# Attention value product of a decoder layer: context and probabilities swap their roles on TensorE, and the result is transposed

## Chip, cores and metric

One core of a Trainium2 chip runs the whole kernel. The metric is the device time of one execution in microseconds.

## What is computed

One decoder layer in float32 for x of 4 x 512 x 256, in three residual parts: a state-space mixer, a cross-attention to a context of 1601 rows of 256 per batch row, and a routed feed-forward (8 experts, 2 per token). The change is in the second:

```python
Q = x @ Wq.T + bq;  K = y @ Wk.T + bk;  V = z @ Wv.T + bv      # y = z = ctx
sim = where(mask, -1e9, Q @ K.T)                               # 512 x 1601 per batch row
attn = softmax(sim, axis=-1)
out = attn @ V
return out @ Wo.T + bo
```

The kernel folds Wv and Wo into one matrix `w_vo`, and multiplies the probabilities with the context itself: (exp(sim) @ ctx) @ w_vo, scaled by the inverse row sum at the end.

## The kernel before

The first phase (`mixer_phase`) treats the four batch rows in a pipeline of bodies b = -1 to 4. Body b runs the scan of row b, the input projections of row b+1 and the attention of row b-1. So bodies 1 and 2 hold all three, body 3 has scan and attention, and body 4 the attention of the last row alone. Each body is written out in 64 steps i, on every engine. The scan of a step is: ScalarE computes `da` (L450), GpSimd `u` (L373), VectorE the scan `h` (L611), and TensorE adds h into the PSUM bank `ysum` by a matmul with the identity (L735; in step i it does the one of step i-1). `da` has two buffers: the one of step i waits for scan i-2. `h` has eight. After each 16 steps VectorE reads `ysum` out (L579 and L586, in the third step of the next run of 16), and the ysum matmul that opens the next run waits for it (L733).

The other work is placed into the steps by a table written by hand, `AT`: a number, or a tuple over the four query tiles q of 128 queries. Each engine walks the steps in order, and inside a step in the order of its code, and waits on semaphores. There is no other scheduler.

A query tile takes: scores in four chunks of keys (L856, banks `pa`), VectorE puts them over the mask fill (L593), row maximum (L597), exp on ScalarE (L501), transposes of the probabilities in four groups (L871, `p_turn`) and their copies to `pT` (L512, `p_copy`), the value product in the same four groups (L885, `av`) into `pv[:, 0:256]`, a copy to `attT` on ScalarE (L519, `av_copy`), the projection with `w_vo` into `pv[:, 256:512]` (L893, `out`), and the residual addition on VectorE (L672, `x2`). The product of the next tile waits for that addition. A value group is four chunks of 128 keys, the last group one chunk of 65 rows.

In the value product the context chunk is the stationary operand, in two halves of 128 columns, and the transposed probabilities `pT` move with 128 columns, so the result comes out transposed, as the projection wants it.

In a step, ScalarE's order is: `da`, softplus for the scan, the work for row b+1 (`res_copy` L474 in steps 32, 35, 40, 42; the silus with their table loads in step 44; the softplus of row b+1 in step 56), then attention by q: exp, `p_copy`, `av_copy`. TensorE's order is: ysum, attention by q (score, `p_turn`, `av`, `out`), dt projections, projections for row b+1.

The second phase, the routed feed-forward, starts when all engines are through the first.

Of the kernel before, what the change touches and what calls it, by code (L numbers as in the profile page):

```python
# [31 lines left out]
def decoder_kernel(nc, io, dims):  # L32
# [44 lines left out]
    "p_turn": ((24, 25, 26, 27), (32, 33, 34, 36), (41, 42, 43, 44), (46, 47, 48, 49)),  # L77
    "p_copy": ((26, 27, 28, 29), (34, 35, 36, 38), (43, 44, 45, 46), (48, 49, 50, 51)),
    "av": ((27, 28, 29, 30), (35, 36, 37, 39), (44, 45, 46, 47), (51, 52, 53, 54)),
    "av_copy": (31, 41, 49, 55), "out": (32, 42, 49, 56), "x2": (34, 43, 51, 57),  # L80
    "ln_f_stat": 58, "ln_f_root": 59, "ln_f_norm": 59, "ln_f_turn": 59, "ln_f_copy": 61, "router": 61, "scores": 63,

    "ln_m_stat": 11, "ln_m_root": 12, "ln_m_norm": 13, "ln_m_turn": 13, "ln_m_copy": 16,
# [7 lines left out]
def mixer_phase(nc, io, dims, env, sem, buf):  # L91
# [17 lines left out]
    with ExitStack() as ctx:  # L109
        def sb(name, shape, dt=F32):  # L110
            return buf(ctx, name, shape, dt)

        def ps(name):
# [40 lines left out]
        row_max = sb("row_max", [P, T])  # L154
        row_sum = sb("row_sum", [P, T])
        row_inv = sb("row_inv", [P, T])
        attT = sb("attT", [P, KD, P])
        ln_buf = [(sb(f"ln_stat{i}", [P, T, 6]), sb(f"ln_mv{i}", [P, T, 2]), sb(f"ln_var{i}", [P, T]),
                   sb(f"ln_log{i}", [P, T]), sb(f"ln_r{i}", [P, T]), sb(f"ln_t{i}", [P, T])) for i in range(3)]
# [28 lines left out]
        q_mm, q_ok, c_mm, c_ok, s_mm, fill_ok, inv_ok, pick_ok, max_ok, nmax_ok, exp_ok, rinv_ok = (  # L188
            sem(n) for n in ("q_mm", "q_ok", "c_mm", "c_ok", "s_mm", "fill_ok", "inv_ok", "pick_ok", "max_ok",
                             "nmax_ok", "exp_ok", "rinv_ok"))  # L190
        pt_mm, pt_ok, av_mm, av_ok, o_mm, xc_ok, x2_ok, r_mm, r_ok = (
            sem(n) for n in ("pt_mm", "pt_ok", "av_mm", "av_ok", "o_mm", "xc_ok", "x2_ok", "r_mm", "r_ok"))
        LN = [{k: sem(f"ln{i}_{k}") for k in ("stat", "mv", "var", "log", "r0", "newton", "xn", "tr", "xT")}
              for i in range(3)]
        XNT = (xnT_m, xnT_a, xnT_a)
# [53 lines left out]
        with nc.Block() as block:  # L249
# [158 lines left out]
            def _(act):  # L408
# [28 lines left out]
                def body(b, scan, inp, att_):  # L437
                    when = AT
                    a, m = b - 1, b + 1
                    exp_and_ln()  # L440
                    for i in range(STEPS):
                        j, n = divmod(i, NST)
                        if scan:
                            if i == 0 and not att_:
                                act.wait_ge(a_ok, 1)
                            if n == 0:
                                act.wait_ge(dt_ok, b * KI + j + 1)

                            wait(act, scan_ok, b * STEPS + i - DS + 1)
                            nc.scalar.activation(da[i % DS][:], dt_[:, j % 2, :], ACT.Exp,  # L450
                                                 scale=a_neg[:, j, n:n + 1]).then_inc(da_ok, 1)
                            for k in range(1, KI):
                                if i == when["softplus"][k]:
                                    softplus(b, k)
                        if inp:
                            if i == when["ln_m_root"]:
                                ln_root(act, 0, m)
                            if i == when["ln_m_copy"]:
                                ln_evacuate(act, 0, m)
                            for k in range(KI):  # L460
                                if i == when["tap"][k]:

                                    if not scan:
                                        act.wait_ge(wi_ld, 48)
                                    act.wait_ge(ip_mm, m * KI + k + 1)
                                    nc.scalar.activation(of_row(xs, m, k), CONV_BANKS[k][:], ACT.Identity, bias=b_conv[:, k:k + 1],
                                                         scale=w_conv[:, k, TAPS - 1:TAPS]).then_inc(tap_ok, 1)
                            for k in range(KI):
                                if i == when["res_copy"][k]:
                                    act.wait_ge(res_mm, m * KI + k + 1)  # L470
                                    if att_ and k == 0:

                                        act.wait_ge(yg_ok, b * KI)
                                    nc.scalar.copy(of_row(gate, m, k), RES_BANKS[k][:]).then_inc(res_ev, 1)  # L474
                            if i == when["silu"]:
                                silus(m)
                            if i == when["b_copy"]:
                                act.wait_ge(b_mm, m + 1)
                                if scan:
                                    act.wait_ge(dt_ok, b * KI + KI)  # L480
                                nc.scalar.copy(b_row, pm[0][0:NST, :]).then_inc(b_ev, 1)
                            if i == when["softplus"][0]:
                                if not scan:

                                    act.wait_ge(w_ld, 16 * 6)
                                    nc.scalar.activation(a_neg[:], a_neg[:], ACT.Exp).then_inc(a_exp, 1)
                                softplus(m, 0)
                        if att_:
                            if i == when["ln_a_root"]:
                                ln_root(act, 1, a)  # L490
                            if i == when["ln_a_copy"]:
                                ln_evacuate(act, 1, a)
                            if i == when["query_copy"]:
                                act.wait_ge(q_mm, a * KD + KD)
                                for k in range(KD):
                                    nc.scalar.activation(xnT_a[:, k, :], pa[k][:], ACT.Identity,  # L496
                                                         bias=bq_k[:, k:k + 1]).then_inc(q_ok, 1)
                            for q in range(T):
                                if i == when["exp"][q]:
                                    act.wait_ge(nmax_ok, a * T + q + 1)  # L500
                                    nc.scalar.activation(sim[:, q % 2, :], sim[:, q % 2, :], ACT.Exp,  # L501
                                                         bias=row_max[:, q:q + 1],
                                                         accum_out=row_sum[:, q:q + 1]).then_inc(exp_ok, 1)
                                if i in when["p_copy"][q]:
                                    g = when["p_copy"][q].index(i)
                                    act.wait_ge(pt_mm, a * NPT * T + NPT * q + g + 1)
                                    if q:
                                        act.wait_ge(av_mm, a * T + q)
                                    chunks = min(4, KC - 4 * g)
                                    rows_in = S2_LAST if chunks == 1 else P  # L510
                                    assert g < NPT - 1 or chunks == 1
                                    nc.scalar.copy(pT[0:rows_in, 4 * g:4 * g + chunks, :],  # L512
                                                   pa[g % 2][0:rows_in, 0:chunks * P].rearrange("p (c m) -> p c m", m=P)
                                                   ).then_inc(pt_ok, 1)
                                if i == when["av_copy"][q]:
                                    act.wait_ge(av_mm, a * T + q + 1)
                                    if q:
                                        act.wait_ge(o_mm, a * T + q)
                                    nc.scalar.copy(attT[:], pv[:, 0:D].rearrange("p (k m) -> p k m", k=KD)).then_inc(av_ok, 1)  # L519
                            if i == when["ln_f_root"]:  # L520
                                ln_root(act, 2, a)
                            if i == when["ln_f_copy"]:
                                ln_evacuate(act, 2, a)
# [170 lines left out]
            def _(pe):  # L694
# [115 lines left out]
                def attention(a, i, scan, inp):  # L810
# [31 lines left out]
                    for q in range(T):  # L842
# [31 lines left out]
                        if i in when["av"][q]:  # L874
# [5 lines left out]
                            pe.wait_ge(pt_ok, NPT * (a * T + q) + g + 1)  # L880
                            for c in range(4 * g, min(4 * g + 4, KC)):
                                w = P if c < KC - 1 else S2_LAST

                                for k in range(KD):
                                    last = nc.tensor.matmul(pv[:, k * P:(k + 1) * P], ctx_n[0:w, c, k * P:(k + 1) * P],  # L885
                                                            pT[0:w, c, :], start=c == 0 and k == 0,
                                                            stop=c == KC - 1 and k == KD - 1)
                            if g == NPT - 1:
                                last.then_inc(av_mm, 1)
                        if i == when["out"][q]:  # L890
                            pe.wait_ge(av_ok, a * T + q + 1)
                            for k in range(KD):
                                last = nc.tensor.matmul(pv[:, D:2 * D], attT[:, k, :], w_vo[:, k, :],  # L893
                                                        start=k == 0, stop=k == KD - 1)
# [650 lines left out]
```

## Time and profile before

| | us |
|---|---|
| median of 3 runs | 1221.5 |
| lowest and highest | 1217.8, 1224.59 |
| profiled execution | 1217.78 |
| its span, first to last instruction | 1216.0 |
| TensorE busy | 1012.2 |
| VectorE, GpSimd, ScalarE busy | 676.0, 592.2, 436.8 |
| mean granted clock of TensorE | 0.913 of full speed |

All times of the trace are microseconds from the start of the span. PE is TensorE's matmuls, PEld its weight loads, which overlap them, ACT is ScalarE, DVE is VectorE, POOL is GpSimd. An fp32 matmul shows as two records, a transpose as one. A busy share is a mean over stages that have different limits; where an engine waits, the releaser named is the one whose signal came last.

### The profile page before, as it was taken

What the parts mean: (1) busy time and instruction counts of PE and PEld (TensorE: products, weight loads), DVE (VectorE), ACT (ScalarE), POOL (GpSimd) and SP (SyncE); (2) the same over time, 40 slices, a digit from 0 to 9 for tenths busy, and PEclk for the clock granted to TensorE, in tenths of its full rate; (3) what the DMA queues carried; (4) which work ended last, traced back from release to release, by engine and by line L of the source; (5) the groups of instructions that cost most, each with busy time, mean ns of one, the idle gap of its engine ahead of it and who ended that gap; (6) DMA issues with size and microseconds to landing.
All of it is one profiled execution on the core that took longest, in us unless ns stands there. A gap on an engine that the chain in (4) does not pass through costs nothing. (4 is left out here: it accounts for less than half of the span.)

```text
span 1216.0 us, 15047 instructions
## 1 busy us (share of the span) xinstructions
PE 1012.2 (83%) x4572; PEld 688.7 (57%) x4573; DVE 676.0 (56%) x1097; ACT 436.8 (36%) x811; POOL 592.2 (49%) x481
## 2 busy tenths in 40 slices
PE   5778777899887989987889997797379999999980
PEld 2333224455553535554445565576368989999980
DVE  4287567786446778545876576233653333343333
ACT  2544553353624325453344442032312222322220
POOL 2275565743544556434586453220088833544505
PEclk9889988899988889989889999799579999999995
DMA  9340021000016000004400004000465333311304
GB/s 325 141 157 0 1 87 53 0 14 1 1 68 209 2 7 7 1 1 145 134 0 14 1 1 139 1 14 16 144 221 134 106 106 106 108 41 35 104 27 138
DMA packets 48949, 85.36 MB, mean 70 GB/s; under 512 B 6292, under 2 KB 38696, under 8 KB 46856
## 3 DMA queue, kind: packets, MB, share of 16 engines
q1 hardware_dynamic: 43032, 65.77, 16.2%
q0 software_dynamic: 5872, 19.02, 5.3%
q8 instruction: 24, 0.39, 0.1%
q14 instruction: 21, 0.17, 0.0%
HBM read 65.64 MB, written 14.55 MB: 66 GB/s over the span
## 5 line engine op out<-in xcount | busy, mean ns | idle before, releaser
L373 POOL TENSOR_TENSOR u<-dtx,b_all 128x512 f32<-128x512 f32 x256 | 327.5, 1291 | 271.5 <-DVE h L611 268.6
L611 DVE TENSOR_TENSOR_SCAN h<-da,u 128x512 f32<-128x512 f32 x256 | 308.6, 1217 | 193.6 <-ACT da L450 128.8
L735 PE MATMUL ysum<-h,ident 128*128 128x512 f32 x512 | 282.9, 658 | 75.7 <-DVE dtx L579 44.0
L450 ACT ACTIVATE da<-dt_,a_neg 128x512 f32<-128x512 f32 x256 | 173.9, 688 | 126.3 <-DVE h L611 125.4
L735 PEld LDWEIGHTS ysum<-h,ident 128*128 128x128 f32 x512 | 97.8, 208 | 187.6 <-issue 63.4
L885 PEld LDWEIGHTS pv<-pT,ctx_n 128*128 128x128 f32 (+1 forms) x832 | 104.7, 198 | 24.9 <-issue 21.6
L885 PE MATMUL pv<-pT,ctx_n 128*128 128x128 f32 (+1 forms) x832 | 106.2, 282 | 1.5 <-DVE x_all L672 1.5
L856 PE MATMUL pa<-ctx_t,xnT_a 128*128 128x401 f32 (+1 forms) x256 | 98.7, 514 | 1.9 <-ACT xnT_a L496 1.4
L1330 DVE TENSOR_TENSOR hid<-act_,ps_u 128x352 f32<-128x352 f32 x78 | 40.5, 521 | 85.6 <-ACT act_ L1184 85.6
L1184 ACT ACTIVATE act_<-ps_g 128x352 f32<-128x352 f32 x78 | 36.3, 466 | 103.0 <-PE ps_u L1441 103.0
L1466 PE MATMUL ps_y<-w_hi,hidT_hi 128*128 x234 | 70.6, 302 | 2.7 <-DVE hidT_lo L1344 2.7
L856 PEld LDWEIGHTS pa<-ctx_t,xnT_a 128*128 128x128 f32 x256 | 48.4, 196 | 43.1 <-issue 18.7
L720 PE MATMUL pm<-xnT_m,w_in 128*128 128x512 f32 x128 | 66.7, 650 | 4.5 <-DVE xs L567 2.7
L1466 PE MATMUL ps_y<-w_lo,hidT_hi 128*128 x234 | 66.4, 284 | 0.0
L1466 PE MATMUL ps_y<-w_hi,hidT_lo 128*128 x234 | 66.2, 283 | 0.0
L1143 POOL DMA_INDIRECT tok<-xn_dram,tok_id x39 | 44.1, 1130 | 35.3 <-DVE tok_id L1312 23.7
L593 DVE COPY_PREDICATED sim<-mask,pa 128x401 f32<-128x401 uint8 x64 | 38.2, 598 | 41.4 <-PE pa L856 41.4
L1344 DVE TENSOR_TENSOR hidT_lo<-ps_h,hidT_hi 128x512 fp32r<-128x512 f32 (+2 forms) x117 | 42.1, 415 | 34.1 <-ACT hidT_hi L1189 34.1
L512 ACT COPY pT<-pa 128x512 f32<-128x512 f32 x64 | 31.9, 504 | 79.6 <-PE pa L871 48.3
L1189 ACT CAST hidT_hi<-ps_h 128x512 fp32r<-128x512 f32 x39 | 22.9, 586 | 104.3 <-PE ps_h L1454 104.3
L1117 POOL TENSOR_TENSOR w_lo<-w_raw,w_hi 128x2816 fp32r<-128x2816 f32 (+1 forms) x12 | 58.6, 4883 | 0.0
L1441 PE MATMUL ps_g<-w_hi,tokT_hi 128*128 x156 | 54.3, 348 | 3.8 <-issue 3.7
(213 smaller groups left out, 1703.9 us busy)
## 6 DMA issues: line engine op xcount, KB each, us to landing
b_all<-b_dram SPq DMA_DIRECT2D x16, 1024.0 KB, 4.6
ctx_t<-in_ctxT SPq DMA_DIRECT2D x4, 1601.0 KB
ctx_n<-in_ctx SPq DMA_DIRECT2D x4, 1536.0 KB
ffn_sorted<-yg SPq DMA_DIRECT2D x1, 4992.0 KB, 22.5
ffn_sorted<-y_sb SPq DMA_DIRECT2D x39, 128.0 KB, 1.7
tok_in<-tok SPq DMA_DIRECT2D x35, 128.0 KB
mask<-in_mask SPq DMA_DIRECT2D x16, 200.1 KB, 2.5
w_raw<-in_w1T SPq DMA_DIRECT2D x4, 704.0 KB, 4.4
```

Of the source, the lines that this page charges most:

```text
L373: nc.gpsimd.tensor_tensor(u[:, i % 2, :], dtx[:, j % 2, :], b_all[:, n, :], ALU.mult).then_inc(u_ok, 1)
L450: nc.scalar.activation(da[i % DS][:], dt_[:, j % 2, :], ACT.Exp, scale=a_neg[:, j, n:n + 1]).then_inc(da_ok, 1)
L611: nc.vector.tensor_tensor_scan(h[:, i % HS, :], da[i % DS][:], u[:, i % 2, :], 0.0, ALU.mult, ALU.add).then_inc(scan_ok, 1)
L720: last = nc.tensor.matmul(bank[:], w_in[:, k, j * P:(j + 1) * P], xnT_m[:, k, :], start=k == 0, stop=k == KD - 1)
L735: nc.tensor.matmul(ysum[:], ident[:], h[:, i % HS, :], start=i % NST == 0, stop=i % NST == NST - 1).then_inc(sum_ok, 1)
L856: last = nc.tensor.matmul(pa[c % 2][:, 0:hi - lo], xnT_a[:, k, q * P:(q + 1) * P], ctx_t[:, k, lo:hi], start=k == 0, stop=k == KD - 1)
L885: last = nc.tensor.matmul(pv[:, k * P:(k + 1) * P], ctx_n[0:w, c, k * P:(k + 1) * P], pT[0:w, c, :], start=c == 0 and k == 0, stop=c == KC ...
L1117: nc.gpsimd.tensor_tensor(w_lo[:, p * NW + lo:p * NW + hi], w_raw[:, p, lo:hi], w_hi[:, p * NW + lo:p * NW + hi].bitcast(F32), ALU.subtrac ...
L1143: pool.indirect_dma_start(tok[:, i, :], None, xn3_dram, bass.IndirectOffsetOnAxis(ap=tok_id[:, i:i + 1], axis=0)).then_inc(tok_ld[i // 2 % ...
L1344: nc.vector.tensor_tensor(hidT_lo[0:rows_in, c:c + n, :], bank[0:rows_in, col:col + n * P].rearrange("p (c m) -> p c m", m=P), hidT_hi[0:r ...
L1441: last = nc.tensor.matmul(out[:, 0:HH], x[:, p, k * P:(k + 1) * P], w[:, at(e % 2 * NW + (first + k * HF), HH)], start=k == 0 and n == 0, ...
L1466: last = nc.tensor.matmul(ps_y[:, 0:D], x[0:rows_in, c, :], w[0:rows_in, at(e % 2 * NW + (2 * NGU + c * D), D)], start=c == 0 and n == 0, ...
```

## The change

The two operands of the value product swap: the chunk of `pT` (128 keys by 128 queries) is stationary, and the context chunk moves with all its 256 columns, in one matmul instead of two. The result is then queries by features. ScalarE copies it to a new buffer `att`, TensorE transposes its two halves back into `pv[:, 0:256]`, and ScalarE copies these to `attT`. The projection waits for the second copy (`at_ok`). The table gets places for the transposes and the second copy, and moves `av_copy` for tiles 1 and 2 and `out` for tile 0 by one step.

```diff
-    "av_copy": (31, 41, 49, 55), "out": (32, 42, 49, 56), "x2": (34, 43, 51, 57),
+    "av_copy": (31, 40, 48, 55), "att_turn": (32, 41, 48, 55), "att_copy": (32, 41, 49, 56), "out": (33, 42, 49, 56),
+    "x2": (34, 43, 51, 57),
...
+        att = sb("att", [P, D])
...
                                 if i == when["av_copy"][q]:
                                     act.wait_ge(av_mm, a * T + q + 1)
-                                    if q:
-                                        act.wait_ge(o_mm, a * T + q)
-                                    nc.scalar.copy(attT[:], pv[:, 0:D].rearrange("p (k m) -> p k m", k=KD)).then_inc(av_ok, 1)
+                                    nc.scalar.copy(att[:], pv[:, 0:D]).then_inc(av_ok, 1)
+                                if i == when["att_copy"][q]:
+                                    act.wait_ge(at_mm, a * T + q + 1)
+                                    nc.scalar.copy(attT[:], pv[:, 0:D].rearrange("p (k m) -> p k m", k=KD)).then_inc(at_ok, 1)
...
-                                for k in range(KD):
-                                    last = nc.tensor.matmul(pv[:, k * P:(k + 1) * P], ctx_n[0:w, c, k * P:(k + 1) * P],
-                                                            pT[0:w, c, :], start=c == 0 and k == 0,
-                                                            stop=c == KC - 1 and k == KD - 1)
+                                last = nc.tensor.matmul(pv[:, 0:D], pT[0:w, c, :], ctx_n[0:w, c, :],
+                                                        start=c == 0, stop=c == KC - 1)
                             if g == NPT - 1:
                                 last.then_inc(av_mm, 1)
+                        if i == when["att_turn"][q]:
+                            pe.wait_ge(av_ok, a * T + q + 1)
+                            for k in range(KD):
+                                last = nc.tensor.transpose(pv[:, k * P:(k + 1) * P], att[:, k * P:(k + 1) * P], ident[:])
+                            last.then_inc(at_mm, 1)
                         if i == when["out"][q]:
-                            pe.wait_ge(av_ok, a * T + q + 1)
+                            pe.wait_ge(at_ok, a * T + q + 1)
```

## Rows read from the trace of the kernel before

**Rows 1.** Busy time by stretch: PE, PEld, DVE, ACT, POOL, then clock, DMA share, GB/s
```profile
200.00:415.00 215.00, 188.27 (x676) 108.36 (x674) 137.52 (x196) 87.64 (x149) 106.19 (x83) 0.91 0.13 42
...
856.00:1216.00 360.00, 295.41 (x1986) 281.02 (x1986) 156.76 (x378) 91.83 (x240) 176.50 (x144) 0.90 0.34 107
```
**Rows 2.** Waits in 200 to 415 us: total, times, longest
```profile
PE ysum L735 <- DVE dtx L579: 12.3, 4, 4.4
...
ACT attT L519 <- PE pv L885: 19.1, 3, 10.5
```
**Rows 3.** Groups by line, whole run: busy us, mean ns of one, idle before
```profile
L885 PEld LDWEIGHTS pv<-pT,ctx_n 128*128 128x128 f32 (+1 forms) x832 | 104.7, 198 | 24.9 <-issue 21.6
L885 PE MATMUL pv<-pT,ctx_n 128*128 128x128 f32 (+1 forms) x832 | 106.2, 282 | 1.5 <-DVE x_all L672 1.5
...
L871 PE MATMUL pa<-ident,sim 128*128 128x128 f32 x192 | 29.1, 277 | 1.4 <-DVE sim L593 0.8 <-ACT pT L512 0.5
L822 PE MATMUL pm<-w_out,yg 128*128 128x256 f32 x128 | 28.5, 381 | 1.6 <-DVE yg L586 1.6
```
**Rows 4.** Timeline, body 1, tile 0: start, length, engine, instruction, idle before
```profile
277.69 1.95 PE L885 MATMUL pv<-pT,ctx_n 128*128 128x128 f32 x16
...
279.48 1.51 PE L856 MATMUL pa<-ctx_t,xnT_a 128*128 128x401 f32 x4
...
285.40 0.59 ACT L474 COPY gate<-pm 128x512 f32<-128x512 f32 x1 [2.10 <-PE pm L720]
...
285.88 1.30 ACT L450 ACTIVATE da<-dt_,a_neg 128x512 f32<-128x512 f32 x2
...
286.61 1.22 DVE L611 TENSOR_TENSOR_SCAN h<-da,u 128x512 f32<-128x512 f32 x1 [1.56 <-ACT da L450]
...
287.39 1.02 PE L735 MATMUL ysum<-h,ident 128*128 128x512 f32 x2
...
288.25 1.03 PE L893 MATMUL pv<-w_vo,attT 128*128 128x256 f32 x4
...
288.36 1.82 DVE L597 TENSOR_REDUCE row_max<-sim 128x1 f32<-128x1601 f32 x1
...
290.32 1.22 DVE L611 TENSOR_TENSOR_SCAN h<-da,u 128x512 f32<-128x512 f32 x1
291.46 0.72 DVE L579 SCALAR_TENSOR_TENSOR dtx<-xs,d_skip,ysum 128x512 f32<-128x512 f32 x1
...
292.24 1.13 PE L735 MATMUL ysum<-h,ident 128*128 128x512 f32 x2 [2.52 <-DVE dtx L579]
```
**Rows 5.** Timeline, body 1, tile 1
```profile
316.60 0.37 ACT L519 COPY attT<-pv 128x256 f32<-128x256 f32 x1 [2.33 <-PE pv L885]
316.87 0.70 ACT L450 ACTIVATE da<-dt_,a_neg 128x512 f32<-128x512 f32 x1
...
322.52 0.60 PE L871 MATMUL pa<-ident,sim 128*128 128x128 f32 x4
...
323.64 0.70 ACT L450 ACTIVATE da<-dt_,a_neg 128x512 f32<-128x512 f32 x1
...
324.36 1.28 ACT L431 ACT_TABLE_LOAD   x1
...
331.87 0.47 PE L871 MATMUL pa<-ident,sim 128*65 128x128 f32 x1 [4.42 <-ACT pT L512]
```
**Rows 6.** Timeline, body 3, tile 1
```profile
706.62 1.23 DVE L611 TENSOR_TENSOR_SCAN h<-da,u 128x512 f32<-128x512 f32 x1
```
**Rows 7.** Timeline, body 4, tile 3
```profile
842.78 0.37 ACT L519 COPY attT<-pv 128x256 f32<-128x256 f32 x1 [6.28 <-PE pv L885]
...
843.21 1.13 PE L893 MATMUL pv<-w_vo,attT 128*128 128x256 f32 x4 [0.46 <-ACT attT L519]
```
**Rows 8.** Busy time and granted clock after the tile 0 spot, bodies 1 and 2
```profile
293.60:297.00 3.40, 3.40 (x6) 1.41 (x5) 1.36 (x2) 0.00 (x0) 1.26 (x1) 0.50 0.00 0
...
496.00:500.00 4.00, 4.00 (x14) 1.99 (x15) 2.62 (x3) 0.79 (x2) 1.81 (x2) 1.00 0.00 0
```

More of the change, by code:

```diff
@@ L190, in mixer_phase @@
                              "nmax_ok", "exp_ok", "rinv_ok"))
-        pt_mm, pt_ok, av_mm, av_ok, o_mm, xc_ok, x2_ok, r_mm, r_ok = (
-            sem(n) for n in ("pt_mm", "pt_ok", "av_mm", "av_ok", "o_mm", "xc_ok", "x2_ok", "r_mm", "r_ok"))
+        pt_mm, pt_ok, av_mm, av_ok, at_mm, at_ok, o_mm, xc_ok, x2_ok, r_mm, r_ok = (
+            sem(n) for n in ("pt_mm", "pt_ok", "av_mm", "av_ok", "at_mm", "at_ok", "o_mm", "xc_ok", "x2_ok", "r_mm", "r_ok"))
         LN = [{k: sem(f"ln{i}_{k}") for k in ("stat", "mv", "var", "log", "r0", "newton", "xn", "tr", "xT")}
```

## The prediction

> **What bounds the kernel now.** I read the stages first. The profiled execution took 1217.8 us: a span of 1216.0 us and 1.8 us around it. Two stages matter: up to 856 us the state-space scan of one batch row runs interleaved, in 64 steps, with attention of the row before; the routed feed-forward follows behind a barrier. All edits lie in the first stage, and the feed-forward (360 us, [rows 1]) waits for its end, so the change is worth what it does to the moment near 856 us. In a body with everything in it (200 to 415 us) TensorE is busy 188 of 215 us and no other engine over 138 [rows 1]. But TensorE is not all of the path: the chain runs through it, is handed to ScalarE and VectorE, and comes back. The waits [rows 2] show two places: TensorE waits 12.3 us in such a body for VectorE's dtx (the read-out that ends a run of 16 steps and frees ysum), and ScalarE waits 19.1 us for TensorE in front of the attT copy. Every engine works through its list in order, and ScalarE makes `da`, without which no scan runs. So I looked at the order of time around the attT copies, step by step; a step's number is found by counting `da`, scans and ysum pairs from the body's first.
>
> **The product itself.** Before, a chunk of 128 keys costs four TensorE records (two column halves, and fp32 shows as two records per matmul) of 128 moving columns; after, two of 256. Sixteen query tiles of 13 chunks: 832 records become 416. In steady flow 16 records of 128 columns take 279.48 - 277.69 = 1.79 us, 0.112 us each; the output projection's four 256-column records last 1.03 us, the pair before the next group fixing 0.216 us each once its own 0.38 us latency is taken off: (1.03 - 0.38) / 3 [rows 4]. A chunk: 4 x 0.112 - 2 x 0.216 = 0.015 us, a tile 0.19 us, all 16 tiles 3.1 us. At the half clock both forms take the time of their columns, so a few groups give nothing: I take -2.6. Upper bound from busy time over all groups [rows 3]: 106.2 us now, against 416 x 28.5/128 = 92.6 us at the price of the 256-column w_out records, -13.6. I take the lower: the 13.6 counts cold stretches and group starts of one and not of the other, while the steady rows are like for like. The loads, 104.7 us of busy time [rows 3], are hidden already: each lasts 0.19 us and more, yet records start every 0.112 us.
>
> A rule of the Trainium skill speaks for more ("TensorE: Matmul & The Clock Gate", section Back-to-back issue gap): in a stream of load and matmul pairs the spacing is set by both, about 81 ns at 128 columns and 131 ns at 512. Read between the two, as an estimate, some 98 ns at 256 columns instead of twice 81 would take 0.4 off the product, 42 us, and the sum below would come out at about 1200 us. The trace's 0.112 against 0.108 us per 128 columns does not agree with that here, so the rule is given only the small chance of the third rival.
>
> **What is added on TensorE.** Two transposes per tile. Four of them show 0.60 us [rows 5] with 0.277 for one [rows 3], so 0.108 each, 0.22 us a tile, 3.5 us in all. By throughput alone, then, the change is worth about nothing: +3.5 - 2.6. What decides is the second hand-over: product, copy, transposes, copy, projection, instead of product, copy, projection.
>
> **Tile 0.** Before, ScalarE's attT copy sits in step 31; then come da 32, the gate copy of step 32 (285.40), da 33 and 34 (285.88). After, `att_copy` stands in step 32, after the gate copy and ahead of da 33, and waits for transposes that TensorE issues in the same step 32. TensorE gets there only after its ysum of step 31 (287.39, issued over 0.86 us), at 288.25, where L893 stands now [rows 4]. The transposes end at 288.64, the copy (0.37 us, [rows 5]) at 289.05, da 33 at 289.7. Scan 33, at 286.61 now, starts at 289.7: 3.1 us late. Queued behind it on VectorE are one pick, the 1.82 us maximum, scan 34 and the read-out (291.46), all back to back already, so they move whole; and TensorE's next ysum, step 32, waits for that read-out, at 292.24 now, after 2.52 us idle [rows 4]. It starts at 295.3, and TensorE has nothing else to do, being in order. +3.1 in each of two bodies. In the third (no gate copy) the same count gives +3.0. Sum +9.2. No slack is there to take it up: da 33 is needed at once and the maximum follows at once.
>
> **Tile 1.** Its attT copy moves from step 41 to 40, ahead of da 41; it cannot start before its product ends (316.60), so da 41, which runs ahead of that end now, goes to 316.9. `att_copy` of step 41 then waits for transposes at 322.52 (where L871 stands), ending 322.9; so da 42, at 316.87 now, goes to 323.2 [rows 5]. Scan 42 follows to 325.15, da 44 needs it (two `da` buffers) and moves from 323.64 to 325.5. Behind da 44 stand the activation tables and the silus (324.36), and TensorE now waits 4.42 us for the copy behind these, at 331.87 [rows 5]. All that moves by 1.9 us, in two bodies. In the third body there are no silus; there scan 43 (706.62 now, [rows 6]) follows scan 42, a pick and the maximum, and lands 3.2 us late; TensorE loses some 2.6. Sum +6.4.
>
> **Tiles 2 and 3.** For tile 2 ScalarE gets one 0.37 us copy more between product and the da 50 that the next read-out needs: 3 x 0.35 = +1.0. For tile 3 `att_copy` in step 56 is behind the softplus there, TensorE idles 2 us at `out`, but waits for scan 57 anyway; the copy moves da 57 by 0.3, 0.3 and 0.1: +0.7. **Last body** (attention alone): 4 x 0.22 of transposes; 0.35 where tile 2's turn stands directly behind its copy; and at the end copy, projection (842.78, 843.21, [rows 7]) gain a whole hop, 0.39 + 0.37 + 0.1, less the 0.22 counted: 0.65. Together +1.9.
>
> **The clock.** Before, after idle of 2.52 us at 292.24, the granted clock is 0.50 from 293.6 to 297 (1.2 GHz of 2.4), while the same spot of the next body, at 496 to 500, stays at 1.00 [rows 8]. With idle of 5.6 us there I expect the fall in the second body too: 3.4 us at half rate cost 1.7. The bounds are nothing and 1.7 at each of six places, 10.2.
>
> Sum: 9.2 + 6.4 + 1.0 + 0.7 + 1.9 - 2.6 + 1.7 = +18.3 us on 1217.8, 1236.1. That execution was the quickest of three; against their median of 1221.5 the same sum gives 1239.8, and between the two I put the forecast at 1238. The terms' bounds: with the product at -13.6 and no clock loss +5.6, 1227 on the median; with all clock losses +26.8, 1248.
>
> **Rivals.** (1) The wait is soaked up: TensorE has work in hand and ScalarE's lateness never reaches it. For it: TensorE is the busiest engine, and ScalarE already waits 19.1 us per body at this copy [rows 2]. Against: at 292.24 and 331.87 TensorE does wait for exactly this chain. Left would be 3.5 + 0.65 + 0.35 - 2.6 = +1.9: 1223.4, no change. Chance 0.11.
>
> (2) Much more clock loss than one fall, or one missed wait of the tile 0 kind in tiles 2 or 3 (3 us in three bodies): +27 and more, 1249 or above. Chance 0.04.
>
> (3) The loads do set the pace in the L885 groups, against the steady rows. Halving them would be worth between 13.6 us and half their busy time, 52 us. Against the 20.9 us of the other terms, it makes the kernel faster by over 0.5% from a saving of 27 us, 0.13 us for each of the 208 chunks, which now cost 0.45. Between 15 and 27 us it ends near no change; at 40 us the time is 1202. Chance 0.05, of which 0.03 on the faster side.
>
> The forecast itself: 0.80. Half a per cent, 6.1 us, is about what this kernel's measurement can tell from no change. Adding up: faster 0.04, same 0.12, slower 0.84. The range 1222 to 1249 takes in the forecast's bounds and most of rival 1.
>
> **What would show it.** In the profile after: L885 with 416 records, 0.216 us apart, busy near 93 us; the new transposes x32. ScalarE's waits would carry a new line, attT waiting for the transposes (about 6 us twice per full body), and TensorE's wait for dtx would rise from 12.3 to 15 us or more in each body; idle ahead of the ysum at the tile 0 spot near 5.6 us instead of 2.52; the wait before the silu-delayed transposes near 6 instead of 4.42. The feed-forward stage stays at 360 us. I am wrong if the tile 0 idle doesn't grow, because something ahead of da 33 already waits that long, or if the records of 256 columns come much closer together than 0.216 us.

## The result and the profile after

The changed kernel takes 1237.7 us, the median of 4 runs (1234.46 to 1243.2), against 1222.64 us (4 runs, 1217.8 to 1224.59) for the kernel before: a ratio of 1.0134, 95% interval 1.0083 to 1.0185. It is slower: 15 us between the medians, 16 by the ratio, which weighs all executions. The profiled execution was the longest of the four, 1243.2 us, with a span of 1241.4 us.

The first stage ends with the copy of the router scores. In the kernel before that was

```profile
855.28 0.19 DVE L683 COPY scores<-pv 128x32 f32<-128x32 f32 x1 [5.68 <-PE pv L903]
```

and in the changed kernel

```profile
873.37 0.19 DVE L686 COPY scores<-pv 128x32 f32<-128x32 f32 x1 [5.68 <-PE pv L908]
```

so the stage grew by 18.1 us. The feed-forward takes the rest, 368 us here against 360.7. In the fourteen profiled executions of this study it took between 358 and 369 us with the same code, so the 7 us are not the change's. The shortest (358.2 us, the filler run below) had 68 us in it with the granted clock at 0.50, the two longest (368.7 and 368.9 us) had 85 and 86. Busy time of the changed kernel in a body with everything in it, and in the feed-forward (columns as in [rows 1]):

```profile
200.00:425.00 225.00, 192.20 (x615) 108.93 (x614) 143.15 (x205) 92.46 (x159) 111.93 (x89) 0.94 0.12 40
874.00:1241.00 367.00, 299.37 (x1986) 284.23 (x1986) 156.94 (x378) 91.93 (x240) 176.27 (x144) 0.89 0.33 105
```

**The product**, the groups that answer to [rows 3] (busy us, mean ns of one):

```profile
L886 PE MATMUL pv<-ctx_n,pT 128*128 128x256 f32 x384 | 93.2, 390 | 1.0 <-DVE x_all L675 1.0
...
L825 PE MATMUL pm<-w_out,yg 128*128 128x256 f32 x128 | 28.4, 380 | 1.6 <-DVE yg L589 1.6
...
L898 PE MATMUL pv<-w_vo,attT 128*128 128x256 f32 x64 | 21.4, 466 | 4.0 <-ACT attT L522 3.9
...
L893 PE MATMUL pv<-ident,att 128*128 128x128 f32 x32 | 6.2, 276 | 0.5 <-ACT att L519 0.5
```

The two forms of L886 (the other, of the 65-row chunks, has 9.5 us) are busy 102.7 us against 106.4 (96.6 and 9.8 by form): 3.7 us less for 416 records instead of 832. The transposes add 6.2 us of busy time, group starts included. TensorE's busy time up to the router scores is 717 us, as before. So the 18 us are not work; they are waits.

**The waits** of 200 to 415 us, which answer to [rows 2]:

```profile
PE ysum L738 <- DVE dtx L582: 16.0, 4, 6.2
...
ACT att L519 <- PE pv L886: 27.9, 4, 9.9
...
ACT attT L522 <- PE pv L893: 8.1, 2, 5.4
```

TensorE's wait for the read-out rose from 12.3 to 16.0 us, and ScalarE now waits in front of both copies.

**Tile 0 in body 1**, the answer to [rows 4]:

```profile
287.84 1.02 PE L738 MATMUL ysum<-h,ident 128*128 128x512 f32 x2
...
288.70 0.38 PE L893 MATMUL pv<-ident,att 128*128 128x128 f32 x2
...
289.12 0.37 ACT L522 COPY attT<-pv 128x256 f32<-128x256 f32 x1 [2.69 <-PE pv L893]
289.38 1.31 ACT L452 ACTIVATE da<-dt_,a_neg 128x512 f32<-128x512 f32 x2
290.11 1.22 DVE L614 TENSOR_TENSOR_SCAN h<-da,u 128x512 f32<-128x512 f32 x1 [4.61 <-ACT da L452]
...
291.87 1.82 DVE L600 TENSOR_REDUCE row_max<-sim 128x1 f32<-128x1601 f32 x1
...
293.84 1.22 DVE L614 TENSOR_TENSOR_SCAN h<-da,u 128x512 f32<-128x512 f32 x1
294.98 0.72 DVE L582 SCALAR_TENSOR_TENSOR dtx<-xs,d_skip,ysum 128x512 f32<-128x512 f32 x1
...
295.75 2.07 PE L738 MATMUL ysum<-h,ident 128*128 128x512 f32 x2 [6.24 <-DVE dtx L582]
...
297.62 1.91 PE L898 MATMUL pv<-w_vo,attT 128*128 128x256 f32 x4
```

Read it as a chain. The ysum of step 31 (287.84), the two transposes behind it (288.70), the second copy (289.12), only then da 33 and 34 (289.38), scan 33 (290.11, after 4.61 us of waiting for da), the maximum, scan 34, the read-out, and the ysum of step 32 at 295.75, for which TensorE waited 6.24 us; it was 2.52 us at 292.24 before. One distance tells it without the drift of the clock: from ysum 31 to ysum 32 it is 4.85 us before and 7.92 us after, and within 0.04 us the same in bodies 1, 2 and 3.

**Tile 1 in body 1**, the answer to [rows 5]:

```profile
321.67 0.37 ACT L519 COPY att<-pv 128x256 f32<-128x256 f32 x1 [2.91 <-PE pv L886]
...
327.59 0.38 PE L893 MATMUL pv<-ident,att 128*128 128x128 f32 x2
...
328.01 0.37 ACT L522 COPY attT<-pv 128x256 f32<-128x256 f32 x1 [5.37 <-PE pv L893]
...
328.28 0.70 ACT L452 ACTIVATE da<-dt_,a_neg 128x512 f32<-128x512 f32 x1
...
331.20 1.28 ACT L433 ACT_TABLE_LOAD   x1
...
334.00 1.13 PE L738 MATMUL ysum<-h,ident 128*128 128x512 f32 x2 [1.27 <-DVE h L614]
...
338.71 0.48 PE L874 MATMUL pa<-ident,sim 128*65 128x128 f32 x1 [3.58 <-ACT pT L514]
```

The second copy waits 5.37 us for transposes at 327.59, holds da 42 (328.28) and through it the tables of the silus, 331.20 against 324.36.

| distance, us | before | after |
|---|---|---|
| ysum 31 to 32 (tile 0), bodies 1, 2, 3 | 4.85, 4.85, 4.89 | 7.92, 7.91, 7.91 |
| ysum 32 to 33 (behind it) | 4.81, 3.12, 2.72 | 6.56, 6.86, 4.43 |
| ysum 41 to 44 (tile 1) | 12.59, 12.59, 6.22 | 13.94, 14.05, 8.56 |

Added up: 9.15, 7.20 and 5.15 us, 21.5 together; the other places give 3.4 back.

The middle row is not the clock alone. The table of the change moved `out` of tile 0 by a step: the projection stood ahead of the ysum of step 32 (288.25 in [rows 4]), inside the wait, and now stands behind it (297.62 above), where it costs. With the granted clock at 1.00 the distance 32 to 33 is 3.12 us in the kernel before (body 2) and 3.98 us with the projection in it (the filler run below); in body 3 it is 1.40 and 2.26 us. So 0.86 us per body, 2.6 in all, is the projection, and the rest is the reduced clock: 7.6 us in the changed kernel against 3.0 in the kernel before, 4.6 us more.

### The profile page after: what moved, and what is told of

Its sections match the earlier page's. It is cut to its first block and busy times, and to the rows that moved or that the text cites. A ratio compares the mean times of both kernels' runs of the same rounds, so it can differ in the third digit from the quotient of the medians.

```text
span 1241.4 us, 14283 instructions
## 1 busy us (share of the span) xinstructions
PE 1016.7 (82%) x4188; PEld 680.1 (55%) x4189; DVE 676.6 (55%) x1097; ACT 441.8 (36%) x827; POOL 591.9 (48%) x481
## 5 line engine op out<-in xcount | busy, mean ns | idle before, releaser
L738 PE MATMUL ysum<-h,ident 128*128 128x512 f32 x512 | 279.8, 652 | 87.0 <-DVE dtx L582 55.1
L886 PE MATMUL pv<-ctx_n,pT 128*128 128x256 f32 (+1 forms) x416 | 102.6, 389 | 1.0 <-DVE x_all L675 1.0
L886 PEld LDWEIGHTS pv<-ctx_n,pT 128*128 128x128 f32 (+1 forms) x416 | 80.0, 195 | 31.9 <-issue 20.7
L396 POOL TENSOR_SCALAR sim<-mask,neg_c 128x1601 f32<-128x1601 uint8 x16 | 25.7, 1606 | 62.7 <-PE pa L874 52.7
```

What stands on the lines that cost most here:

```text
L738: nc.tensor.matmul(ysum[:], ident[:], h[:, i % HS, :], start=i % NST == 0, stop=i % NST == NST - 1).then_inc(sum_ok, 1)
L886: last = nc.tensor.matmul(pv[:, 0:D], pT[0:w, c, :], ctx_n[0:w, c, :], start=c == 0, stop=c == KC - 1)
```

## The experiments

Each was timed beside the kernel before on the same chip. The distance from ysum 31 to 32 is the one of body 1. The ratio weighs all executions and need not be that of two medians. "Stage 1" is the start of the last copy of the router scores in the profiled execution; it is 855.3 us in the kernel before and 873.4 in the changed kernel. "Not granted" is the span times the part of TensorE's clock that was withheld (one minus the mean granted clock), a mean over the executions: 110 to 111 us for the kernel before, 103.3 for the changed kernel. Two microseconds at half clock make one of it, so a difference of it is an estimate of the most that the clock cost or gave back; where TensorE idles, half clock costs nothing.

| run | median us | ratio to before, 95% | ysum 31 to 32 | stage 1 | not granted |
|---|---|---|---|---|---|
| second copy of tile 0 one step later | 1221.4 | 1.0004, 0.9971 to 1.0038 | 4.86 | 857.0 | 99.2 |
| tile 1 spread too | 1228.2 | 1.0054, 1.0031 to 1.0077 | 4.85 | 864.9 | 110.1 |
| product alone | 1214.2 | 0.9958, 0.9919 to 0.9998 | 4.85 | 856.1 | 108.4 |
| product alone, again | 1215.8 | 0.9987, 0.9951 to 1.0023 | 4.85 | 843.2 | 108.8 |
| hop alone | 1239.6 | 1.0148, 1.0098 to 1.0198 | 7.91 | 875.9 | 107.4 |
| filler | 1229.4 | 1.0048, 1.0031 to 1.0066 | 7.91 | 872.7 | 96.4 |
| maximum later | 1226.9 | 1.0046, 1.0022 to 1.0070 | 5.79 | 859.6 | 99.4 |
| both repairs | 1227.0 | 1.0036, 1.0001 to 1.0070 | 4.19 | 851.1 | 104.7 |
| both repairs, again | 1220.4 | one time only | 4.19 | 852.5 | 96.3 |
| before, maximum later | 1208.2 | 0.9873, 0.9854 to 0.9891 | 2.73 | 843.6 | 100.7 |
| transposes only | 1217.1 | 0.9965, 0.9945 to 0.9985 | 4.86 | 853.6 | 103.3 |
| hop off the chain | 1219.2 | 0.9974, 0.9954 to 0.9995 | 2.73 | 853.5 | 103.4 |

**Second copy of tile 0 one step later.** One number of the table:

```diff
-    ... "att_copy": (32, 41, 49, 56), ...
+    ... "att_copy": (33, 41, 49, 56), ...
```

> The changed kernel with the second copy of tile 0 (att_copy) one step later, in step 33, behind da 33; nothing else. Theory (ScalarE, held in step 32 for transposes issued in the same step, delays da 33 and by it scan 33, the maximum, the read-out and the ysum of step 32): the +3.07, +3.06 and +3.02 us seen at that ysum in bodies 1, 2 and 3 go away, idle there is back to about 2.5 us, and with it a part of the half clock behind it; stage 1 ends 9 to 14 us earlier than in the changed kernel, time about 1226 us. Rival (the added transposes and copies cost by their sheer throughput, or TensorE had work in hand anyway): nothing moves, 1237 us.

1221.4 us: the loss is gone, 16 us for one step. All transposes, copies and waits are still there; only da 33 stands ahead of the copy now. Its timeline (the copy, da 34, the ysum of step 32):

```profile
289.88 0.37 ACT L522 COPY attT<-pv 128x256 f32<-128x256 f32 x1 [2.09 <-PE pv L893]
290.15 0.70 ACT L452 ACTIVATE da<-dt_,a_neg 128x512 f32<-128x512 f32 x1
...
293.46 1.12 PE L738 MATMUL ysum<-h,ident 128*128 128x512 f32 x2 [3.18 <-DVE dtx L582]
```

The wait is 3.18 us, and the distance 4.86 us as in the kernel before. The rivals of throughput and of soaked-up waits fall. It won more than the 9 to 14 us expected. In the two profiles the first stage is 16.4 us shorter: 9.1 us at the ysum of step 32, and 6.7 us directly behind it, where the clock is no longer reduced in bodies 1 and 2 (3.98 us from ysum 32 to 33 in both) and less so in body 3. That the time is level with the kernel before doesn't mean that nothing is left: tile 1's delay and the moved projection are still there, and less of the clock was withheld (99.2 us against 111.0 on that chip).

**Tile 1 spread too.**

```diff
-    "av_copy": (31, 40, 48, 55), "att_turn": (32, 41, 48, 55), "att_copy": (33, 41, 49, 56), "out": (33, 42, 49, 56),
-    "x2": (34, 43, 51, 57),
+    "av_copy": (31, 41, 48, 55), "att_turn": (32, 42, 48, 55), "att_copy": (33, 43, 49, 56), "out": (33, 43, 49, 56),
+    "x2": (34, 44, 51, 57),
```

> As the run before, and tile 1 spread too: first copy back in step 41, transposes 42, second copy and projection 43, residual addition 44. Theory: the +2.3 us at the ysums of steps 42 and 43 go too in each of three bodies, some of which the clock gives or takes back; 3 to 7 us under the run before, near 1221 us, level with the kernel before the change. Rival (the residual addition one step later holds the next tile's product): no gain over the run before, or a loss of up to 2 us per body.

It lost 7 us against the run before. Between the two, in bodies 1 and 2, the distances to the ysums of steps 42 and 43 shrink by 1.52 and 0.57 us, and the one to step 44 grows by 1.88: the hop was moved by a step, not taken off. In body 3, which has no silus, it did go (6.38 us from ysum 41 to 44, against 8.56). So the places that were edited gained 2.6 us, and the first stage became 7.9 us longer. What is left goes with the clock: the profiled execution had 149 us of half clock up to the router scores, against 122 in the run before, and the distance from ysum 32 to 33 rose from 3.98 to 5.67 and 6.99 us in bodies 1 and 2, although nothing was moved there. Why the clock fell there again was not tried.

**Product alone**, twice.

```diff
-                                for k in range(KD):
-                                    last = nc.tensor.matmul(pv[:, k * P:(k + 1) * P], ctx_n[0:w, c, k * P:(k + 1) * P], pT[0:w, c, :], ...)
+                                last = nc.tensor.matmul(pv[:, 0:D], pT[0:w, c, :], ctx_n[0:w, c, :], ...)
```

> The kernel before with only the operands of the value product swapped: 416 records of 256 columns, no transposes, no second copy, old table. Left out: the transposing back, so the projection gets its operand untransposed. Theory (spacing of 0.216 us against 2 x 0.112): 3 us faster than before, 1219 to 1220 us. Rival (loads set the pace): 13 to 42 us faster, 1180 to 1210 us.

> The same kernel as the run with the product alone (operands swapped, nothing transposed back), for a tighter interval: theory 3 us faster than before by spacing; the first time its median was 9 us under. Above 6 us in both would say that the spacing alone doesn't tell the gain; the rival of loads that set the pace wants 13 us or more.

1214.2 and 1215.8 us. Within their intervals lie the 3 us by spacing, and hardly more than twice that in the second; 13 us or more lies outside both, so loads did not set the pace. The times of both sets fall into two groups, 1211 to 1216 us (14 of 22) and 1224 to 1229 us, so the median says more about their shares than about the product.

The groups differ in the clock. The mean granted clock is 0.913 to 0.916 in all 14 of the lower group, 0.904 to 0.907 in all 8 of the upper. One execution of each was profiled, with the same kernel: the first stage ends at 843.2 us in the lower and at 856.1 in the upper, and up to there the clock was halved for 124 and 148 us. Half of the difference, 11.9 us, is as an estimate nearly all of the 12.9 us. The distance from ysum 31 to 32 is 4.85 us in both; the one from 32 to 33 in body 1, where the clock was reduced in one of them, is 3.12 and 4.81.

**Hop alone.** The changed kernel with the old product put back, the reverse of the diff above.

> The changed kernel with the old product of 832 records of 128 columns, all else of the change kept: first copy, transposes, second copy, new table. The result is transposed once too often, so the projection's operand is another one than in the reference. Theory: the hop with its places carries all of the loss; 2 to 4 us slower than the changed kernel, about 1241 us, +3 us at the ysum of step 32 in each body. Rival (loads set the pace and the gain hides part of the loss): 13 us or more slower than the changed kernel, 1250 us or above.

```profile
297.85 2.07 PE L738 MATMUL ysum<-h,ident 128*128 128x512 f32 x2 [6.24 <-DVE dtx L582]
```

1239.6 us and the same 6.24 us wait. The whole loss is in the hop and its places. The median is 1.9 us over the changed kernel, as the product's term said, but the two intervals overlap nearly whole, so this doesn't measure the product.

**Filler.** At the end of step 32 on TensorE:

```diff
+                    if i == when["att_turn"][0] and scan:
+                        ...
+                        for n in range(12):
+                            nc.tensor.matmul(pm[0][:, 0:D], ident[:], w_vo[:, n % 2, :], start=True, stop=True)
```

> The changed kernel with twelve more fp32 matmuls of 256 columns (identity times w_vo into the free bank pm0, about 5.2 us of TensorE time whose result nothing reads) placed at the end of step 32, where TensorE idles 6.2 us for the read-out. Theory (the idle is followed by 6.8 us at half clock in each of three bodies, in which some 5 us of work run at half rate): the granted clock behind the spot stays at 1.00, the loss of 2 to 3 us per body goes, about 1230 us; the +3 us at the ysum of step 32 itself stays. Rival (the clock has no part in the loss): 1237 us or a little over.

24 records more in each of bodies 1 to 3 that nothing needs, and 8 us less: 1229.4 us, as expected. The filler, and the ysum that still comes 7.91 us after its forerunner:

```profile
288.89 5.34 PE L907 MATMUL pm<-w_vo,ident 128*128 128x256 f32 x24
...
295.29 1.12 PE L738 MATMUL ysum<-h,ident 128*128 128x512 f32 x2 [1.05 <-DVE dtx L582]
```

What changed is what follows. The granted clock (the column behind the five engines) behind the tile 0 spot of bodies 1, 2 and 3, in the changed kernel

```profile
296.00:303.00 7.00, 7.00 (x16) 3.92 (x17) 2.57 (x3) 0.48 (x2) 1.68 (x2) 0.64 0.01 2
500.00:507.00 7.00, 7.00 (x15) 4.12 (x16) 2.76 (x3) 0.00 (x0) 1.87 (x2) 0.59 0.00 0
695.00:702.00 7.00, 7.00 (x19) 4.14 (x20) 3.79 (x4) 1.91 (x4) 1.67 (x2) 0.62 0.00 0
```

and with the filler

```profile
296.00:303.00 7.00, 7.00 (x25) 3.83 (x25) 3.33 (x4) 3.53 (x5) 1.27 (x1) 1.00 0.00 0
500.00:507.00 7.00, 5.95 (x23) 3.56 (x22) 5.15 (x7) 0.42 (x1) 2.15 (x2) 1.00 0.00 0
695.00:702.00 7.00, 7.00 (x30) 4.46 (x29) 4.46 (x5) 3.97 (x6) 1.27 (x2) 1.00 0.01 2
```

TensorE idled 6.24 us in the one, 1.05 us in the other; behind the first the clock was at 1.2 GHz for most of the stretch, behind the second at 2.4 GHz throughout. The next distance, 32 to 33, falls from 6.56, 6.86 and 4.43 us to 3.98, 3.98 and 2.26. This agrees with the Trainium skill ("TensorE: Matmul & The Clock Gate", section Part 1: The HAM clock gate), by which the reduced clock is the default and activity lifts it. That the clock costs 2.2 to 2.9 us behind this spot, 7.6 in all, is shown. It is not shown that this made the kernel's 8 us. In the profiled pair nearly all of the 7.6 us was lost again at other half-clock places: the first stage ended only 0.7 us earlier, and 9.7 of the 10.4 us between these two executions lie in the feed-forward, whose code is the same. Over all executions the mean granted clock was 0.920 to 0.923 against 0.914 to 0.919, which is 6.9 us less withheld, so most of the 8 us goes with the clock, but not at the place that was filled.

**Maximum later.**

```diff
-    ... "max": (20, 25, 33, 42), ...
+    ... "max": (20, 25, 34, 42), ...
```

> The changed kernel with only the row maximum of tile 2 one VectorE step later (34 instead of 33), so that it stands behind the read-out. Theory (scan 33, pick, 1.82 us of maximum, scan 34 and read-out move as one chain in front of the ysum of step 32): that ysum comes 1.9 us earlier in each body, idle ahead of it 4.3 instead of 6.2 us; 6 to 8 us faster than the changed kernel, near 1231 us. Rival (something else holds the ysum, or the later maximum holds exp of tile 2 at step 36): no gain.

```profile
294.06 1.49 PE L738 MATMUL ysum<-h,ident 128*128 128x512 f32 x2 [4.11 <-DVE dtx L582]
```

The distance shrinks by 2.12 us in each body, and the time falls by 10.8 us, more than the 6.4 us of the three places and more than the 6 to 8 expected. So the maximum was in the chain. The remaining 4 us go with the clock, of which 99.4 us were withheld, against 103.3.

**Both repairs**, twice.

```diff
-    ... "max": (20, 25, 33, 42), ... "att_copy": (32, 41, 49, 56), ...
+    ... "max": (20, 25, 34, 42), ... "att_copy": (33, 41, 49, 56), ...
```

> The changed kernel with both repairs: second copy of tile 0 in step 33, maximum of tile 2 in step 34. Theory: another 1.9 us per body off the 1221.4 us of the repair alone, some 1214 to 1216 us, faster than the kernel before the change. Rival (once the hop is off the chain, the maximum is covered too): 1221 us.

> The same kernel as the run with both repairs, once more with a profile: its ten times fell into 1217 to 1223 and 1231 to 1232 us. If this execution is of the slower group, theory (clock): more half-clock time in the first stage than the 147 us of the profiled execution; rival: the feed-forward stage is longer, with the first stage the same.

The expectation failed. At the spot only 0.67 us was gained over the first repair, not 1.9:

```profile
288.36 0.37 ACT L522 COPY attT<-pv 128x256 f32<-128x256 f32 x1 [2.09 <-PE pv L893]
288.62 0.70 ACT L452 ACTIVATE da<-dt_,a_neg 128x512 f32<-128x512 f32 x1
...
289.35 1.22 DVE L614 TENSOR_TENSOR_SCAN h<-da,u 128x512 f32<-128x512 f32 x1 [1.34 <-ACT da L452]
...
291.27 1.13 PE L738 MATMUL ysum<-h,ident 128*128 128x512 f32 x2 [2.52 <-DVE dtx L582]
```

The second copy (L522) waits 2.09 us for its transposes, da 34 starts right behind it, and scan 34 right behind da 34, after 1.34 us of waiting for it: with the maximum gone, the hop was on the chain again, one `da` further. The ten times lie at 1216.7 to 1223.2 and at 1230.9 to 1232.0 us, five each. The repeat fell at 1220.4 us, into the lower group, and both profiles are of that group: 107 and 114 us of half clock up to the router scores (the 147 us of the expectation count a stretch to its end in the feed-forward). What sets the upper group apart is the clock here too: mean granted clock 0.919 to 0.923 in the lower five, 0.907 to 0.909 in the upper five.

**Hop off the chain.**

```diff
-    ... "att_copy": (32, 41, 49, 56), "out": (33, 42, 49, 56), "x2": (34, 43, 51, 57), ...
+    ... "att_copy": (34, 41, 49, 56), "out": (34, 42, 49, 56), "x2": (35, 43, 51, 57), ...
```

(and the maximum of tile 2 in 34)

> The changed kernel with the second copy of tile 0 in step 34, behind da 34 as well, projection 34, residual addition 35, and the maximum of tile 2 in step 34. Theory (with the copy in step 33, da 34 started at 288.7 us, right behind it, and held scan 34; the earlier place frees it): ysum of step 32 another 1.4 us per body earlier than in the run with the copy in 33 and the maximum in 34; 4 to 6 us under that run's 1227 us, 1221 to 1223 us. Rival (the residual addition in step 35 holds the product of tile 1, placed there): no gain or a loss.

```profile
287.00 1.30 ACT L452 ACTIVATE da<-dt_,a_neg 128x512 f32<-128x512 f32 x2
...
289.34 1.21 DVE L614 TENSOR_TENSOR_SCAN h<-da,u 128x512 f32<-128x512 f32 x1
...
291.25 1.12 PE L738 MATMUL ysum<-h,ident 128*128 128x512 f32 x2 [1.06 <-DVE dtx L582]
```

da 33 and 34 run together before the copy, the wait is 1.06 us, and the distance is 2.73 us, 1.46 less than with both repairs, as expected. 1219.2 us, a little under the 1221 to 1223 expected and a quarter of a per cent under the kernel before.

**Before, maximum later.**

> The kernel before the change with only the maximum of tile 2 in step 34. Theory: the same 1.9 us per body as in the two runs above, for the read-out is on the chain here too (2.52 us of idle at that ysum); about 1217 us, and the run with both repairs is level with it within 3 us, as the product gives 3 us and the transposes take 3.5. Rival: no gain, 1223 us, and the changed kernel with both repairs is the quicker one by more than 3 us.

```profile
292.06 1.12 PE L735 MATMUL ysum<-h,ident 128*128 128x512 f32 x2 [0.41 <-DVE dtx L579]
```

1208.2 us, 14 us or 1.3% under the kernel before and the best of all: one number in the table. The distance is 2.73 us, 2.12 less in each of three bodies, 6.4 us. The rest goes with the clock: 100.7 us were withheld, against 110.2.

Against the changed kernel in its best order it leads by 11 us, not by the 3 expected. In the profiles the first stage differs by 9.9 us, with 132 us of half clock in both, so this is nearly the price of the second hand-over without the clock. Tile 1's hop is 5.9 us of it (14.14, 14.15 and 8.56 us from ysum 41 to 44 there; 12.22, 12.47 and 6.22 here). The moved projection is 2.6 us (3.88 us from ysum 33 to 34 there, 3.02 here, in each body). From the last ysum to the router scores it is 2.3 us more; the rest cancels within 1 us.

**Transposes only.** Ahead of each tile's first value group in the kernel before:

```diff
+                            if g == 0:
+                                for k in range(KD):
+                                    nc.tensor.transpose(pv[:, k * P:(k + 1) * P], w_vo[:, k, 0:P], ident[:])
```

> The kernel before the change with two more fp32 transposes per tile (of w_vo, into pv, whose result the first value matmul overwrites) ahead of its first value group: the added TensorE work without the hand-over to ScalarE and back. Theory: 0.22 us a tile, +3.5 us over the kernel before, and no step of 3 us at the ysum of step 32. Rival (transposes cost by throughput or by the clock what the change lost): +10 us or more.

```profile
293.57 1.13 PE L735 MATMUL ysum<-h,ident 128*128 128x512 f32 x2 [2.53 <-DVE dtx L579]
```

1217.1 us: faster than without them, by 0.15 to 0.55%. The wait at the tile 0 spot is what it was. The rival of 10 us falls. The +3.5 didn't show in the time either, but this doesn't mean that the transposes cost nothing: 103.3 us of clock were withheld against 109.6, and if these 6.3 us are taken off, as an estimate, the run is up to 1.6 us slower. Why the clock was reduced less was not tried.

## Why the prediction came out as it did

The forecast was 1238, measured 1237.7, and the +18.3 us of the sum stand against +18.1 in the first stage of the profiled pair. The mechanism is the one forecast: the second hand-over delays `da` and by it scans and read-out, and the first experiment shows it for tile 0. That the sum fits so closely is luck, since several terms missed, in both directions.

- **Tile 0**, +3.1, +3.1, +3.0 at ysum 32: the distance grew by 3.07, 3.06 and 3.02, and moving the copy by one step took exactly this away. I had expected 5.6 us of idle and it is 6.24, since TensorE is through its transposes sooner than it was through the projection. The projection itself I put at nothing: it moved from inside this wait to behind it, and costs 0.86 us in each of three bodies, +2.6. ScalarE's wait in front of the second copy is 2.69 us, not about 6.
- **Tile 1**, +1.9, +1.9, +2.6: the silus' tables start 6.84 us later than before, of which 5.07 us were there already at ysum 40, so 1.77; the distance grew by 1.35, 1.46 and 2.34. But TensorE's wait for the copy behind the silus fell to 3.58 us, where I had it rise to about 6: it was itself late by scan 43 (1.27 us of waiting at 334.00) and arrived later. The delay was right and the place where it shows was wrong.
- **Clock**, one fall in body 2, +1.7: with the projection taken out, the reduced clock behind tile 0 cost 4.6 us more than before, 0.9, 2.9 and 0.9 by body, so too little at the spot. Over the first stage it went the other way: 132 us of half clock against 139 before, about 3 us given back as an estimate. So everything but the clock made some 21 us, more than the 16.6 that the sum had without it, and the clock hid the difference.
- **Product**, -2.6 within -3.1 to -13.6: the records of 256 columns start 0.216 us apart as read, and busy time says -3.7. Product alone is compatible with both and excludes -13.6. The spacing, not the busy rows, was the right guide: I had 93 us busy at the price of the w_out records, and it is 102.7.
- **Transposes by throughput**, +3.5: alone they came with a kernel 4.7 us quicker, which went with the clock. The term is neither confirmed nor refuted. A term of a few microseconds of TensorE work drowns here in what the half clock takes or gives from kernel to kernel.
- **Tile 3**, +0.7: between ysum 55 and 57 nothing is left of it (4.62 us against 4.56 in bodies 1 and 2, 2.58 against 2.73 in body 3).
- **Last body**, +1.9: the end copy and projection gained their hop, and the projection of tile 3 stands 12.1 us ahead of the scores now as before (861.28 and 873.37; 843.21 and 855.28). Yet from the last ysum to the scores it is only 0.3 us more, 100.4 against 100.1; in the two kernels with the maximum later it was 2.3 us. What gave the rest back here was not traced.
- **Feed-forward**: 360 us was expected unchanged; it moves by 11 us from one execution to the next, whatever the kernel, and with the time at half clock in it.

Rival 1, that the wait is soaked up, falls by the first experiment; rival 3, the loads, by the product alone. Rival 2's clock loss happened at its three spots, smaller than the distances suggest, but not in the total.

## What to carry to other kernels

In an order written by hand, a new hand-over costs little by its work and much by its step. Give the copy that waits for another engine a step behind the work which that other engine's next wait depends on. Check the whole chain (here da, scan, maximum, read-out), as freeing one link puts the next on the path. And price what moves along: a projection that was free inside a wait cost 0.86 us per body once it stood behind it. The long idle before a matmul is where to look first, also without a change: moving one 1.82 us maximum behind the read-out was worth more than the whole rearrangement of the product.

## What the runs showed that I had not expected

- Kernels with more work for TensorE were faster twice: with 24 more records in each of three bodies by 8 us, with 32 transposes by 4.7 us. Both times some 6 to 7 us less of the clock was withheld.
- The times of one kernel can lie in two groups some 10 us apart (product alone, both repairs), and the groups are those of the mean granted clock: 0.913 to 0.916 against 0.904 to 0.907, and 0.919 to 0.923 against 0.907 to 0.909. So 3 us can't be read off a median; the distance between two instructions, the same to 0.05 us in three bodies, can.
- A gain of 2.12 us at three places came out as 14 us in the kernel before and 11 us in the changed one. As an estimate the clock is the rest: 9.5 and 3.9 us less of it was withheld. Why a shorter wait in one place changes the clock in others was not settled.
